# Loads of repeated rows split into halves and quarters of the partitions, and fewer idle matmuls, in a compressed-interaction recommendation kernel

### Which function is being tuned?

```python
e = jnp.stack([tbl_0[ids[:, 0]], ..., tbl_31[ids[:, 31]]], axis=1)   # b, 32, 16
x0 = xk = e
for W in (W0, W1, W2):                                # (32, 32, 64), (32, 64, 64), (32, 64, 64)
    xk = jax.nn.relu(jnp.einsum('bmd,bhd,mhk->bkd', x0, xk, W))
    outs.append(jnp.sum(xk, axis=2))
h = jnp.concatenate([z, dense_ctx], axis=1)           # b, 192 + 16
h = jnp.maximum(h @ W_top1 + b_top1, 0.0)             # 512
h = jnp.maximum(h @ W_top2 + b_top2, 0.0)             # 256
y = h @ W_top3
```

### What was edited?

x_bc is loaded in two transfers of 64 partitions for a unit (H = 64) and not in one of 128; the second half of the partitions holds features 16 further on, so the weights' layout on the host goes from quadrants to halves. x_left is loaded in four transfers of 32 partitions. x_rep becomes x_right: four transfers of 32 partitions, the last two of which start 16 rows further on. The x_right load of chunk A is issued from ACT's queue, the others from SP's; ACT squares its first 32 partitions as before. The spreads of chunk A read x_right and wait for it, and not for x_left. Waits count the added transfers. The three idle matmuls at the start and the 15 after gathers are gone; the one in the tower stays. The amount of data, the products, the contractions and all written orders stay, but for x_right of A.

```diff
+        def load_x_right(eng, c):
+            eng.wait_ge(s_stored[c], 16 * 2)
+            for q in range(GROUPS):
+                eng.dma_start(x_right[c][q * M:(q + 1) * M, :], rows_from(c, right_offset(q))).then_inc(s_xright[c], 16)
...
             def load_staggered(c):
-
                 sp.wait_ge(s_stored[c], 16 * 2)
-                sp.dma_start(x_left[c][:, 0, :], rows_from(c, 1, [[GROUPS * N, GROUPS], [N, M], [1, N]])
-                             ).then_inc(s_staggered[c], 16)
-
-            def load_x_rep(c):
+                for q in range(GROUPS):
+                    sp.dma_start(x_left[c][q * M:(q + 1) * M, 0, :], rows_from(c, left_offset(q))
+                                 ).then_inc(s_staggered[c], 16)
+
+            def load_x_bc(c, u):
                 sp.wait_ge(s_stored[c], 16 * 2)
-                sp.dma_start(x_rep[c][:], rows_from(c, 0, [[0, GROUPS], [N, M], [1, N]])).then_inc(s_xrep[c], 16)
-
-            def load_x_bc(c, u):
-
-                sp.wait_ge(s_stored[c], 16 * 2)
-                sp.dma_start(x_bc[c][:, tiles(u), :].rearrange("p t n -> p (t n)"),
-                             rows_from(c, 1 + first_feature(u * TILES), [[GROUPS * N, GROUPS], [0, M], [1, TILES * N]])
-                             ).then_inc(s_loaded[c, u], 16)
+                by_half = x_dram[c, 0].rearrange("(q t) n -> q (t n)", q=2)
+                for q in range(2):
+                    run = by_half[q, u * TILES * N:(u + 1) * TILES * N].unsqueeze(0).broadcast_to([H, TILES * N])
+                    sp.dma_start(x_bc[c][q * H:(q + 1) * H, tiles(u), :].rearrange("p t n -> p (t n)"), run
+                                 ).then_inc(s_loaded[c, u], 16)
...
             load_staggered(A_)
-            load_x_rep(A_)
             sp.dma_start(w2_sb[:], w2).then_inc(s_w[2], 16)
...
             nc.scalar.activation(ones_out[:], ones[:], ACT.Copy)
+            load_x_right(act, A_)
             square(A_)
...
-                    nc.vector.stream_shuffle(x_bc[A_][:, t, :], x_left[A_][:, 0, :], [first_feature(t)] * M
+                    nc.vector.stream_shuffle(x_bc[A_][:, t, :], x_right[A_][:], [t] * M
...
             pe.wait_ge(s_idle, 1)
-            keep_warm(WARM_UPS[0], acc[:, D_, :])
-            keep_warm_to(range(0, 8))
             pe.wait_ge(s_folded, 2)
             start_layer1(A_)
             accumulate((1, A_, 0))
-            keep_warm_to(range(8, 12))
             start_layer1(B_)
             accumulate((1, B_, 0))
-            keep_warm_to(range(12, 15))
             start_layer1(C_)
```

More of the change, by code:

```diff
@@ L45 @@
 DVE_SLOTS, POOL_SLOTS = 6, 3
-WARM_UPS = (3, 1)
+WARM_UPS = 1
 def build(nc, places, table, w0a, w0b, w1, w2, ctx_t, wt1, wt2, wt3, pairs, bias1, bias2, x_dram, out):
@@ L72, in build @@
         x4 = sbs("x4", [P, COLS])
-        x_rep = sbs("x_rep", [P, N])
+        x_right = sbs("x_right", [P, N])
         x_left = sbs("x_left", [P, L1_TILES, N])
@@ L115, in build @@
         s_folded = sem("w0_folded")
-        s_xrep = sems("x_rep_ready")
+        s_xright = sems("x_right_ready")
         s_squares = sems("squares_ready")
@@ L165, in wait_x_bc @@
             else:
-                eng.wait_ge(s_loaded[c, u], 16)
+                eng.wait_ge(s_loaded[c, u], 16 * 2)
         def wait_product(eng, x):
@@ L186, in wait_accumulated, with rows_from @@
             eng.wait_ge(s_used[layer, c], 1 if layer == 1 else UNITS)
+        def rows_from(c, row):
+            return bass.AP(x_dram.tensor, x_dram[c].offset + row * N, [[N, M], [1, N]])
+        def load_x_right(eng, c):
+            eng.wait_ge(s_stored[c], 16 * 2)
+            for q in range(GROUPS):
+                eng.dma_start(x_right[c][q * M:(q + 1) * M, :], rows_from(c, right_offset(q))).then_inc(s_xright[c], 16)
         @block.sync
@@ L232, in _ @@
             load_staggered(C_)
-            load_x_rep(C_)
+            load_x_right(sp, C_)
             load_x_bc(B_, 2)
@@ L236, in _ @@
             load_x_bc(B_, 3)
-            load_x_rep(D_)
+            load_x_right(sp, D_)
             load_staggered(D_)
@@ L282, in square @@
             def square(c):
-                act.wait_ge(s_xrep[c], 16)
-                nc.scalar.activation(squares[c][:], x_rep[c][0:M, :], ACT.Square).then_inc(s_squares[c], 1)
+                act.wait_ge(s_xright[c], 16 * GROUPS)
+                nc.scalar.activation(squares[c][:], x_right[c][0:M, :], ACT.Square).then_inc(s_squares[c], 1)
             def rectify(layer, c):
@@ L344, in turn_left_factors @@
             def turn_left_factors(c):
-                dve.wait_ge(s_staggered[c], 16)
+                dve.wait_ge(s_staggered[c], 16 * GROUPS)
                 for t in range(1, L1_TILES):
@@ L350, in spread_features @@
             def spread_features(u):
-                dve.wait_ge(s_staggered[A_], 16)
+                dve.wait_ge(s_xright[A_], 16 * GROUPS)
                 for t in range(u * TILES, (u + 1) * TILES):
-                    nc.vector.stream_shuffle(x_bc[A_][:, t, :], x_left[A_][:, 0, :], [first_feature(t)] * M
+                    nc.vector.stream_shuffle(x_bc[A_][:, t, :], x_right[A_][:], [t] * M
                                              ).then_inc(s_spread[u], 1)
@@ L359, in multiply @@
                 if layer == 1:
-                    dve.wait_ge(s_xrep[c], 16)
+                    dve.wait_ge(s_xright[c], 16 * GROUPS)
                     dve.wait_ge(s_turned[c], L1_TILES - 1)
-                    right, left = x_rep[c][:], x_left[c][:]
+                    right, left = x_right[c][:], x_left[c][:]
                 else:
@@ L460, in keep_warm @@
                     nc.tensor.matmul(psum, idle[:, 0:P], idle[:], start=True, stop=True)
[L462 to L466, removed]
             def contract(w, z_tile, c, first, last):
@@ L558, in _ @@
             pe.wait_ge(s_sums3[B_], 2)
-            keep_warm(WARM_UPS[1], acc[:, B_, :])
+            keep_warm(WARM_UPS, acc[:, B_, :])
             pe.wait_ge(s_sums3[C_], 2)
@@ L571, in _, with right_offset, left_offset, by_halves @@
             nc.tensor.matmul(tower3_psum, halves[:], pairs_sb[:], start=True, stop=True).then_inc(s_m3, 1)
[L574 to L592, removed]
+def right_offset(q):
+    return T2 * (q // 2)
+def left_offset(q):
+    return right_offset(q) + 1 + GROUPS * q
+def by_halves(w):
+    return np.asarray(w).reshape(2, T2, H, H).transpose(0, 2, 1, 3).reshape(P, T2, H)
 def kernel(**inputs):
@@ L610 @@
     p = np.arange(P)
-    left = np.broadcast_to(p[:, None] % M, (P, L1_TILES))
-    right = np.stack([shifted(t) for t in range(L1_TILES)], axis=1)
+    right = np.broadcast_to((p[:, None] + right_offset(p[:, None] // M)) % M, (P, L1_TILES))
+    left = (p[:, None] + left_offset(p[:, None] // M) + np.arange(L1_TILES)) % M
     own = w0[p % M, p % M][:, None, :]
@@ L624 @@
         give("table_dram", np.concatenate([inputs[f"tbl_{f}"] for f in range(M)], axis=0)),
-        give("w0a_dram", np.concatenate([w0[left, right], own], axis=1)),
-        give("w0b_dram", w0[right, left]),
-        give("w1_dram", by_quadrants(inputs["L0_rec_W1"])),
-        give("w2_dram", by_quadrants(inputs["L0_rec_W2"])),
+        give("w0a_dram", np.concatenate([w0[right, left], own], axis=1)),
+        give("w0b_dram", w0[left, right]),
+        give("w1_dram", by_halves(inputs["L0_rec_W1"])),
+        give("w2_dram", by_halves(inputs["L0_rec_W2"])),
         give("ctx_dram", list(np.asarray(inputs["dense_ctx"]).reshape(NCORES, B, NCTX).transpose(0, 2, 1))),
```

4 lines of the change are left out of this document (1 added, 3 removed).

### What does the profiler show before the change?

The page is one execution under the profiler, slowest core; times in us unless marked ns, Lnnn a source line. Parts: engine busy times, 40 slices in busy tenths (PEclk is TensorE's granted clock), DMA queues, the critical chain, the costliest instruction groups (busy, mean ns, idle before and its releaser), DMA issues.

```text
span 124.1 us, 1928 instructions; the slowest of 8 cores (120.5 to 124.1 us)
## 1 busy us (share of the span) xinstructions
PE 75.8 (61%) x668; PEld 55.7 (45%) x668; DVE 50.1 (40%) x109; ACT 22.7 (18%) x80; POOL 34.9 (28%) x29
## 2 busy tenths in 40 slices
PE   3949824993000029999395295051956454999992
PEld 2314203530000025398374294041855435999970
DVE  1010037728000099901942722510070990499520
ACT  3000001013000015431606900000420000611220
POOL 1678777600000000707000000007000029994000
PEclk9999997569955555799859959655556955599999
DMA  1911193112222222222222222223672220000000
GB/s 31 187 60 22 25 209 66 50 42 71 89 95 104 93 104 102 104 97 100 104 107 106 99 99 110 106 103 123 164 212 99 104 95 20 0 3 5 0 0 0
DMA packets 5789, 10.27 MB, mean 83 GB/s; under 512 B 1987, under 2 KB 3652, under 8 KB 5780
## 3 DMA queue, kind: packets, MB, share of 16 engines
q1 hardware_dynamic: 5268, 10.02, 24.6%
q0 software_dynamic: 512, 0.13, 1.5%
HBM read 9.89 MB, written 0.26 MB: 82 GB/s over the span
## 4 chain that ended last, share of the span: by engine, by line
DMA 42%; SPq 30%; PE 14%; issue 8%; POOL 3%; DVE 0%; ACT 0%; POOLq 0%; DVEq 0%; ACTq 0%
DMA x_bc<-x_dram 21%; SPq L214 18%; DMA x_dram<-x 17%; PE acc L470 11%; SPq L195 4%; DMA x<-table_dram,rows 3%; SPq L204 2%; POOL zp L267 2%; SPq L193 2%; SPq L209 2%; DMA places_sb<-places_dram 1%; SPq L203 1%; PE acc L501 1%; POOL x L274 1%; PE acc L460 1%
## 5 line engine op out<-in xcount | busy, mean ns | idle before, releaser
L470 PE MATMUL acc<-z,w_sb 128*64 128x128 f32 x448 | 37.8, 335 | 31.6 <-DVE z L368 27.2
L470 PEld LDWEIGHTS acc<-z,w_sb 128*64 128x64 f32 x448 | 33.7, 174 | 34.3 <-issue 34.3
L368 DVE TENSOR_TENSOR z<-x_bc,right 128x1024 f32<-128x1024 f32 x24 | 28.2, 1216 | 28.1 <-DMA x_bc<-x_dram 23.4
L267 POOL TENSOR_TENSOR zp<-x_bc,xk 128x1024 f32<-128x1024 f32 x8 | 18.7, 2355 | 70.5 <-DMA x_bc<-x_dram 44.2
L460 PE MATMUL acc<-idle 128*128 128x512 f32 x38 | 24.1, 786 | 3.8 <-DMA x<-table_dram,rows 1.9
L274 POOL DMA_INDIRECT x<-table_dram,rows x16 | 15.8, 988 | 4.9 <-issue 4.0
L290 ACT ACTIVATE right<-acc 64x128 f32<-64x128 f32 x32 | 8.0, 251 | 46.4 <-PE acc L470 43.3
L460 PEld LDWEIGHTS acc<-idle 128*128 128x128 f32 x38 | 8.9, 252 | 16.5 <-issue 16.5
L470 PE MATMUL acc<-zp,w_sb 128*64 128x128 f32 x128 | 10.9, 328 | 7.0 <-POOL zp L267 7.0
L470 PEld LDWEIGHTS acc<-zp,w_sb 128*64 128x64 f32 x128 | 9.5, 170 | 7.8 <-issue 7.8
L347 DVE LOAD_MASK_SELECT x_left<-x_left x12 | 0.2, 14 | 29.4 <-DMA x_left<-x_dram 29.4
(11 more groups left out here) (26 smaller groups left out, 12.2 us busy)
## 6 DMA issues: line engine op xcount, KB each, us to landing
x_bc<-x_dram SPq DMA_DIRECT2D x12, 512.0 KB
w_sb<-w_dram SPq DMA_DIRECT2D x2, 512.0 KB
x_left<-x_dram SPq DMA_DIRECT2D x4, 128.0 KB
x_rep<-x_dram SPq DMA_DIRECT2D x4, 128.0 KB
wt_sb<-wt_dram SPq DMA_DIRECT2D x1, 512.0 KB
x<-table_dram,rows POOLq DMA_INDIRECT x16
x_dram<-x SPq DMA_DIRECT2D x8, 32.0 KB
wt1a_sb<-wt_dram SPq DMA_DIRECT2D x1, 256.0 KB
```

The source lines that it names most:

```text
L267: nc.gpsimd.tensor_tensor(z_slot(x), x_bc[c][:, tiles(u), :], for_tiles(xk[layer - 1, c][:]), ALU.mult).then_inc(s_zp[layer, c], 1)
L368: nc.vector.tensor_tensor(z_slot(x), left, for_tiles(right), ALU.mult).then_inc(s_z[layer, c], 1)
L470: mm = nc.tensor.matmul(acc[h * H:(h + 1) * H, c, 0:HALF], w, z_tile[:, half(h)], start=first, stop=last)
```

### How fast was the old version?

| | us |
|---|---|
| median of 3 runs | 127.77 (126.8 to 128.0) |
| profiled execution, its own time | 126.0 |
| its span, slowest core (5) | 124.1 |
| spans of the eight cores | 120.5 to 124.1 |
| span of core 0 | 122.6 |
| busy: PE, PEld, DVE, ACT, POOL | 75.8, 55.7, 50.1, 22.7, 34.9 |
| HBM traffic | 9.89 MB read, 0.26 MB written |
| mean granted TensorE clock, core 5 | 0.766 of full |

### What did the forecast say?

The bound was taken to be the queue of loads from x_dram, with x_bc on four DMA engines. Contractions end at 75.6, + 7.0 tail = 82.6 us on core 0, 84.1 on the slowest, +1.9 = 86.0; forecast 87, range 79 to 102.

### Faster or slower?

The edit saved 25.8% of the run time.

The changed kernel takes 94.74 us (median of 4 runs, 93.96 to 97.14) where the kernel before takes 127.88 us beside it (126.8 to 128.48): a ratio of 0.742, with a 95% interval of 0.732 to 0.753. In some executions the chip is in a slower state; ratios and intervals leave those out, and none is given where too few are left. The profiled execution took 94.77 us for a span of 92.8 us. I had said 87, with a range of 79 to 102: the direction and the range held, the number is 8 us too low.

The account below looks back on a forecast made before the run.

Parts of the forecast that it names:

- ACT's issue price: x_right of A on ACT's queue: 0.5 to 1.2 us a step, landing between 17.5 and 20.5, costing nothing.
- the wait before 3A0: TensorE, in order, stands 3.5 us until ACT makes GpSimd's copy of layer 2 of A, at 52.9.
- the tail of 7.0 us: From the first tower matmul to the end of the span: 7.0 us, untouched by the change.
- Rival (a): x_bc loads: one run read by all engines is slow, 150 GB/s, 3.5 us a unit, time near 100; chance 0.17.
- DVE above 8 tenths from 43 to 70: Sign in the profile after: DVE busy above 8 tenths from 43 to 70 us.
- the sign for being wrong: Small loads queue behind x_bc units longer than 2 us, since turns C and D hold all of DVE's later work.
- Rival (b): TensorE stays cold: 35 units at 1.73 us each, a span of 107.5, time 111; chance 0.05.
- Rival (c): x_bc halves not spread wider: 4.8 us a unit on four engines, added issues +7, time 134; chance 0.03.
- I take the near end, 1.75 us: An x_bc unit in two halves: 1.75 us, from the weight load's 302 GB/s; other bound 4.9 us at 106 GB/s.
- stored C 28: SP's queue, core 0: store of C issued by 26.2, seen stored at 28, then four x_left C to 30.
- stored D 36.5: SP's queue, core 0: store of D at 34.2, seen stored at 36.5, then x_right D to 38.5, x_left D to 40.5.
- the slowest is 1.5 longer: Span of the slowest core: 1.5 us longer than core 0's 82.6, so 84.1.

Follow-up runs that it names:

- the run with four groups: Changed kernel with x_bc back in one transfer a unit whose DRAM pattern begins with 4 groups, all else as changed: 131.01 us, kernel before 128.05 beside it.
- The order run: Changed kernel with only SP's order altered, stores of C and D ahead of the x_bc units: 94.73 us, ratio 0.740, against 96.29 for the changed kernel.
- second set of runs: The changed kernel itself measured again, unaltered, on another chip: 96.29 us, ratio 0.752.

### Why the prediction held, and where it was 8 us low

Right, by its own steps: x_bc's share rises to 1; SP's long issues of L214 are gone; the issue step (0.42 to 0.46 us for the small loads, 0.53 to 0.61 for x_bc, against 0.5); ACT's issue price, 1.80 us for four, hidden; SP's order up to the issue of the store of B, to 0.1 us (17.4 for 17.5); the first units of TensorE cold and hidden, 1.98 us for the first; the wait before 3A0, 3.86 us on core 3 and 4.22 on core 6 against 3.5, with the clock at half behind it; GpSimd's five products in 11.7 us; the tail of 7.0 us. Rival (a)'s mechanism is false: one run at 128 partitions moves 325 GB/s. Of the signs, DVE above 8 tenths from 43 to 70 did not come (19.9 of 27 us on core 6), and the sign for being wrong did: small loads queued behind x_bc. Rival (b) did not come: the clock is full from 67 on, though it falls to half twice before that on three cores. Rival (c)'s mechanism is shown by the run with four groups.

Wrong:

1. *"I take the near end, 1.75 us"* for a unit. It is 524 KB at 235 GB/s, 2.23 us. The bound came from a row with 128 partitions, and the term with 64 was taken to be the same because the row length was. For the eight units C0 to D3 that is 8 x 0.48 = 3.8 us. It is the mis-sized term of the sum, within the range's 1.7 to 3.6.

2. *"stored C 28"* and *"stored D 36.5"*: the step that a store or small load lands 2 us after its issue. Behind a unit in the same queue the store of C took from 26.77 to 31.83, 5.06 us in core 6's chain, that of D 2.74; the store of B, behind w2, had taken 4.09. x_left of C was issued 3.9 us late, 1.1 of it from the store of B, and with slower issues (3.18 us for x_left of D) the eight last units began at 45.74 for 40.5, 5.2 us late. The text named this as what would make it wrong above all, and priced it at nothing. The order run gives 1.6 us of it back in time.

D3 and GpSimd's end are 10.5 us late on core 6 (79.1 for 68.6): these two make 9.0 of it, and 1.5 are not taken apart. Of the 10.5, 5 were cover that my sum had without saying so: it let TensorE end 7.0 us after GpSimd's last product, and in fact TensorE ends 2.1 us after it. What bounds core 6 is x_bc to 67.3, then GpSimd's products 2D3 and 3A3 to 72.1, and from there TensorE, ten units without a wait. My sum had TensorE bound by its own 23 units from 52.9. Left: 81.1 for 75.6, 5.5 us.

3. *"the slowest is 1.5 longer"*. It is 4.7 longer than core 6, 3.2 us more. The order of the first loads now stands in the path: before, x_bc on four engines was the queue that everything waited for, and cores that began 4 us later were at their last wait for x_bc within 2.2 us of each other (it begins at 72.8 to 75.0); now a late start of SP can be a late end. In the second set of runs the four late cores span 91.3 to 93.7 and the other four 86.9 to 89.2. In the first set the two groups overlap, 89.1 to 92.8 and 88.1 to 91.9: there the falls of TensorE's clock on cores 0, 4 and 5 count as well. My sum had 2.0 us for one such fall; core 5 pays 2.4 for it (7.01 us for five units, where the next five take 4.55) and has another at layer 1 of D that my sum did not have. That these two make the difference is read from the traces; no run could take either away. And the split into 5.5 and 3.2 us holds for core 6 alone, the fastest: measured against core 5 nearly all of the miss would stand in the first term.

86.0 + 5.5 + 3.2 = 94.7, and the profiled execution took 94.77. The microsecond that I had added for the median did not come: the median is 94.74. None of the miss lies in the warm-ups, whose removal the runs put at a gain of 0 to 3%. That the time came within 8 us, with the x_bc unit at 1.75 for 2.23 us and the stores late as well, owes something to the 5 us of cover: that part is luck.

### What carries over to other kernels?

A DMA share of 1.0 says that the engines are busy, not that the transfer is fast: read GB/s beside it, and take the price of a new transfer from a row with the same number of partitions, not only the same row length. When a slow stream of transfers becomes fast, what was hidden behind it comes forward, the wait of small stores behind large loads in one queue and the late start of some cores; price each of these at the row that shows it, not at nothing. And read the chain of more than one core: here five were held by the stream and three by a matmul engine at half clock, which the slowest core's page alone does not tell.

### What did the runs show of the hardware?

- On sixteen engines a transfer into 64 partitions moved 235 to 249 GB/s on core 6 and one into 128 partitions 325 to 346, from the same sources; by the means of eight cores 230 to 232 against 281 to 293. Of the halves, one alone moved 209, both at a time, from two queues, 303.
- A 4 KB packet took a median of 275 ns in the one case and 159 ns in the other, with the engines' share at 1.0 in both.
- All engines may read one run of 4 KB at once: 230 GB/s against 232 from own rows, means of eight cores, into 64 partitions. No penalty worth planning for.
- A 32 KB store behind a unit of 512 KB in the same queue took 5.06 us instead of the 2.04 that the first store took on the same core.
- The granted clock read 1.00 at 37.44 on core 6 and at 41.08 on core 3, where a unit of 16 took 1.98 us, the half-clock price of the earlier trace rows. In these two traces the column agrees with the matmuls only after its first fall; the mean duration of a matmul is the better witness.
- On one die, SP's instructions took 0.72 us for some 12 us early in the execution, in the kernel before and in those after it.
